# Vision transformer layer on one core: the first loads split over two issuing engines with a semaphore per use, and the second embedding in a PSUM bank of its own

## The chip, the cores and the metric

The kernel runs on one core of a Trainium2 chip. The metric is the time of one execution on the device in microseconds (us). The engines named here are TensorE (PE), VectorE (DVE), ScalarE (ACT), GpSimd (POOL) and SyncE (SP); 16 DMA engines of the core move data between HBM and SBUF.

## The reference, cut to what matters

```python
h = embed(x)                       # 32 images, 96x96x3, patches 16x16 -> 36 tokens + 1 class token, width 256
h = h + layernorm(attention(layernorm(h)))   # 16 heads of 16, causal within an image, biases, gamma, beta
# switch feed-forward: each token goes to the one of 8 experts with the highest probability
p = softmax(layernorm(h) @ switch_w + switch_b)
h = h + max(p) * (gelu(t @ w1[e] + b1[e]) @ w2[e] + b2[e])   # t = layernorm(h), e = argmax(p), 256 -> 1024 -> 256
```

There are 32 x 37 = 1184 token rows, all float32.

## The kernel before

The token phase takes the images in 11 groups (GROUPS) of three, so one group is T = 111 token rows on 111 partitions. The expert phase follows it and works on blocks of 32 rows of one expert. Each engine has its own program; semaphores tie them together. In the token phase all engines run `step(t, ...)` for t = 0 to 11, a software pipeline: in step t, PE embeds group t, projects and scores group t - 1, weighs the values of group t - 2, and routes group t - 4.

What matters here is the beginning. Step 0 on PE is `embed(0)` and `embed(1)` (12 matmuls each, line L768, both into the left half of PSUM bank 4, called `p_h`), then `turn_normed(0)` (L779), which transposes the normalised rows of group 0 with the identity matrix. Step 1 on PE is, in order: a wait for `qk_loaded`, `project_qk(0)` (16 matmuls, L789), a wait for `attn_loaded` and for `dve_ready` 8, `project_v(0)` (L800), `keep_clock` (12 matmuls for nothing, L751), `score(0, 0)` (L812 adds the causal mask, L816 multiplies q by k), `turn_normed(1)`, the transposition of b1 (L924), and `score(0, 1)`.

Step 0 on DVE adds two tables for the embedding (L1284, after `embed_loaded`), adds the sum to the embedding of group 0 (`embed_rows`, L1068), takes mean and variance (L1057, L1063); POOL makes the inverse deviation from them (L432, L435), DVE normalises (`normalize`, L1082), PE transposes (L779), and ACT copies the result to SBUF (`copy_normedT`, L627). Then DVE does `embed_rows(1)` and its moments, waits for `qk_loaded`, and prepares: `next_slot`, the masks cast to bf16 (L1219), and the biases of q and k (L1220, L1222). In step 1 it adds the bias to the values (`copy_values`, L1112) and finds the maxima of the scores (L1106). ACT copies q and k out of PSUM (L589, L593) and takes the softmax (L616).

All first loads are issued by SP, one after the other, in this order. One row of a transfer is one contiguous run in one partition. Sizes are KB of 1024 bytes; the last columns say which semaphore a transfer counts on, before and after.

| transfer | rows x bytes | KB | before | after |
|---|---|---|---|---|
| patches 0 | 128 x 2664 | 333 | `patches_loaded` | the same, SP |
| w_embed, 3 pieces | 3 x 128 x 2048 | 768 | `w_embed_loaded` 0 to 2 | the same, SP |
| position | 111 x 1024 | 111 | `embed_loaded` | `embed_loaded`, ACT |
| first_row | 111 x 1024 | 111 | `embed_loaded` | `embed_loaded`, ACT |
| identity | 128 x 512 | 64 | `embed_loaded` | `ident_loaded`, ACT |
| patches 1 | 128 x 2664 | 333 | `second_patches_loaded` | the same, SP |
| w_qk | 128 x 4096 | 512 | `qk_loaded` | `w_qk_loaded`, SP |
| b_qk | 128 x 16 | 2 | `qk_loaded` | `table_loaded`, ACT |
| table | 128 x 912 | 114 | `qk_loaded` | `table_loaded`, ACT |
| masks | 111 x 3176 | 344.3 | `qk_loaded` | `masks_loaded`, SP after rows4 |
| w_v | 128 x 2048 | 256 | `attn_loaded` | `w_v_loaded`, SP before rows4 |
| rows4 (bv, bo, gamma, beta) | 128 x 4096 | 512 | `attn_loaded` | `rows4_loaded`, SP |
| w_o | 128 x 2048 | 256 | `attn_loaded` | `attn_loaded`, SP |
| w_switch, b_switch, b1 | 3 x 128 x 64, 32, 256 | 44 | `attn_loaded` | `attn_loaded`, ACT |
| ids (a clear in HBM) | 16 x 2400 | 37.5 | `ids_cleared` | the same, SP |

After these SP goes on with the patches of group 2 (once `embed(1)` has ended) and with the expert weights, 16 transfers of 1024 KB (128 x 8192 bytes each), spread over the token phase.

## Time and profile before

| what | value |
|---|---|
| time before, median of 3 runs | 309.41 us (308.07 to 311.54) |
| the profiled execution | 310.24 us, of which the span from first to last instruction is 308.3 us |
| mean granted TensorE clock of the profiled execution | 0.910 |
| PE busy | 259.5 us (84% of the span) |
| DVE, ACT, POOL busy | 179.1, 178.1, 104.9 us |
| TensorE clock at its lower level in the beginning | in the profile's windows from 16 to 26 us, see the rows |

A row of the profile's timeline has the start in us, the duration in us, the engine, the line of the kernel, the instruction, the tiles, and in brackets the idle time before it with what ended it. SPq, ACT or POOLq before a DMA means the instruction that issues it. The granted clock is a share of full speed: 1.00 is 2.4 GHz, 0.50 is 1.2 GHz.

### The profile page before, as it was taken

Reading aid. Unit: us, or ns where it says so; the run is one execution under the profiler, and the core shown is the slowest. Engines: PE = TensorE matmul, PEld = TensorE weight load, DVE = VectorE, ACT = ScalarE, POOL = GpSimd, SP = SyncE. Lnnn points to the kernel's source line nnn. Section 1 sums busy time; section 2 is a strip of 40 time slices with the busy share of each in tenths; the row PEclk is TensorE's granted clock in tenths of the full one; section 3 lists DMA queues with packets and bytes.
Section 4 is the critical chain, followed back from the end, with each engine's and each line's share of the span. In section 5 each row is a group of like instructions: output and inputs, shape, how many; then the busy total and the mean of one; then the engine's idle time right before and its main releaser. Section 6 shows DMA issues by size and latency. Waiting matters only on the chain.

```text
span 308.3 us, 7554 instructions
## 1 busy us (share of the span) xinstructions
PE 259.5 (84%) x2505; PEld 178.0 (58%) x2505; DVE 179.1 (58%) x510; ACT 178.1 (58%) x597; POOL 104.9 (34%) x133
## 2 busy tenths in 40 slices
PE   8549999999999999999877319088999999999950
PEld 7347777878778787787655218023454455545420
DVE  1223366586766867668674481434777777776640
ACT  1006876878868788687882121054766666666420
POOL 0110202205133151431513531556366666652120
PEclk9969999999999999999995555679999999999995
DMA  7791747467154262710100121678777888786100
GB/s 218 240 320 46 284 186 306 171 285 206 26 195 127 86 202 57 299 35 2 30 19 16 31 51 16 187 240 272 236 214 275 259 253 272 251 247 237 37 17 17
DMA packets 17713, 49.87 MB, mean 162 GB/s; under 512 B 2986, under 2 KB 3528, under 8 KB 15628
## 3 DMA queue, kind: packets, MB, share of 16 engines
q1 hardware_dynamic: 13452, 37.82, 36.2%
q0 software_dynamic: 4224, 11.58, 12.6%
q8 instruction: 20, 0.33, 0.5%
q14 instruction: 17, 0.14, 0.2%
HBM read 45.38 MB, written 4.03 MB: 160 GB/s over the span
## 4 chain that ended last, share of the span: by engine, by line
PE 61%; DMA 16%; ACT 10%; issue 4%; DVE 3%; POOL 2%; SPq 1%; POOLq 0%; DVEq 0%; ACTq 0%
PE bank L989 13%; PE bank L1008 12%; ACT arena L616 9%; PE bank L789 6%; PE bank L768 5%; DMA arena<-in_masks_dram 4%; PE bank L816 4%; DMA arena<-in_patches_dram 3%; PE bank L1020 3%; PE bank L825 3%; PE bank L849 3%; PE bank L800 3%; DMA ids_dram<-token_ids,slot 3%; PE bank L857 2%; PE bank L812 2%
## 5 line engine op out<-in xcount | busy, mean ns | idle before, releaser
L616 ACT ACTIVATE arena<-bank,top 111x111 f32<-111x111 f32 x176 | 59.5, 387 | 15.8 <-DVE top L1106 15.8
L989 PE MATMUL bank<-expert_weights,arena 128*32 x88 | 41.8, 618 | 2.1 <-ACT arena L710 1.2
L616 ACT ACTIVATION_READ_ACCUMULATOR arena<-bank,top 111x1 f32 x176 | 42.4, 241 | 0.0
L1008 PE MATMUL bank<-arena 128*32 128x256 f32 x528 | 42.2, 381 | 0.0
L989 PE MATMUL bank<-arena 128*32 128x512 f32 x264 | 42.0, 619 | 0.0
L1008 PE MATMUL bank<-expert_weights,arena 128*32 x176 | 41.7, 381 | 0.1
L466 POOL DMA_INDIRECT ids_dram<-token_ids,slot x11 | 16.4, 1492 | 69.3 <-DVE slot L1193 40.8
L695 ACT ACTIVATE arena<-expert_weights 128x1024 f32 x22 | 23.2, 1057 | 24.1 <-PE bank L989 13.2
L1106 DVE TENSOR_REDUCE top<-bank 111x4 f32<-111x444 f32 x44 | 25.2, 614 | 8.2 <-PE bank L816 8.2
L768 PE MATMUL bank<-arena 128*111 128x256 f32 x120 | 29.2, 395 | 0.5 <-DMA arena<-in_patches_dram 0.5
L1008 PEld LDWEIGHTS bank<-expert_weights,arena 128*32 128x32 f32 x176 | 18.5, 110 | 19.3 <-issue 8.2
L702 ACT ACTIVATE arena<-expert_weights 128x1024 f32 x22 | 23.1, 1055 | 9.7 <-PE bank L1008 9.7
L1396 DVE COPY arena<-expert_weights 128x1024 f32 x22 | 16.2, 738 | 18.6 <-PE bank L1008 18.6
L789 PE MATMUL bank<-arena 128*128 128x111 f32 x176 | 23.3, 290 | 4.2 <-DMA arena<-in_masks_dram 4.2
L989 PEld LDWEIGHTS bank<-expert_weights,arena 128*32 128x32 f32 x88 | 9.6, 113 | 26.3 <-issue 24.9
L789 PEld LDWEIGHTS bank<-arena 128*128 128x128 f32 x176 | 22.2, 205 | 4.4 <-DMA arena<-in_masks_dram 4.4
L768 PEld LDWEIGHTS bank<-arena 128*111 128x111 f32 x120 | 21.1, 182 | 5.7 <-issue 0.9
L825 PE MATMUL bank<-ident,arena 111*111 111x111 f32 x176 | 21.7, 270 | 2.6 <-ACT arena L616 2.5
L825 PEld LDWEIGHTS bank<-ident,arena 111*111 111x111 f32 x176 | 20.1, 180 | 4.7 <-ACT arena L616 3.7
L1407 DVE TENSOR_TENSOR arena<-bank,arena 128x512 f32<-128x512 f32 x22 | 15.1, 684 | 12.9 <-PE bank L989 10.0
L1390 DVE COPY arena<-expert_weights 128x1024 f32 x22 | 15.4, 705 | 11.7 <-issue 8.8
L816 PE MATMUL bank<-arena 32*111 32x222 f32 x176 | 22.2, 368 | 0.0
(126 smaller groups left out, 524.4 us busy)
## 6 DMA issues: line engine op xcount, KB each, us to landing
expert_weights<-in_experts_dram SPq DMA_DIRECT2D x16, 1024.0 KB, 7.9
arena<-in_experts_dram SPq DMA_DIRECT2D x22, 512.0 KB, 4.5
arena<-in_patches_dram SPq DMA_DIRECT2D x10, 333.0 KB, 5.6
rows_dram<-arena SPq DMA_DIRECT2D x11, 222.9 KB
arena<-in_w_embed_dram SPq DMA_DIRECT2D x3, 256.0 KB, 3.9
arena<-in_w_qk_dram SPq DMA_DIRECT2D x1, 512.0 KB
arena<-in_rows_dram SPq DMA_DIRECT2D x1, 512.0 KB, 5.1
arena<-in_masks_dram SPq DMA_DIRECT2D x1, 344.3 KB
```

The costliest lines, as they stand in the source:

```text
L466: nc.gpsimd.indirect_dma_start(ids_dram[:, :], slots, token_ids[0:T, g:g + 1], None) \
L616: ins = nc.scalar.activation(probs[0:T, n * T:(n + 1) * T], scores[r][0:T, j * T:(j + 1) * T], ACT.Exp, bias=top[0:T, n:n + 1], accum_out= ...
L695: nc.scalar.activation(w1_half(w1_strip[2], half), w1_half(w1_of(e), half), ACT.Copy) \
L702: nc.scalar.activation(w2_half(w2_strip[2], half), w2_half(w2_of(e), half), ACT.Copy) \
L768: ins = mm(p_h, pixels[:, k * T:(k + 1) * T], w_embed_sb[:, k * EMBED:(k + 1) * EMBED], start=(k == 0), stop=(k == KP - 1))
L789: ins = mm((p_q if m < 2 else p_k)[:, m % 2 * T:(m % 2 + 1) * T], w_qk_sb[:, (k * 4 + m) * P:(k * 4 + m + 1) * P], normedT[:, k * T:(k + 1 ...
L816: ins = mm(scores[r][0:T, two], qT[32 * r:32 * r + 32, c * T:(c + 1) * T], kT[32 * r:32 * r + 32, two], start=False, stop=True, skip_group ...
L825: ins = turn(scores[r][0:T, j * T:(j + 1) * T], probs[0:T, n * T:(n + 1) * T], ident[0:T, 0:T])
L989: ins = mm(p_hidden[half][rows_of(strip), :], xT[:, k * P + strip * STRIP:k * P + (strip + 1) * STRIP], w1, start=(k == 0), stop=(k == KE ...
L1008: ins = mm(p_ffn[q % 2][rows_of(strip), 0:EMBED], hT[:, f * P + strip * STRIP:f * P + (strip + 1) * STRIP], w2, start=(f == 0), stop=(f == ...
L1106: v.tensor_reduce(top[0:T, 4 * r:4 * r + 4], scores[r][0:T, 0:4 * T].rearrange("p (j s) -> p j s", s=T), AX.X, ALU.max, negate=True).then_ ...
L1396: v.tensor_copy(w2_half(w2_strip[1], half), w2_half(w2_of(e1), half)).then_inc(w2_copied[1], 1)
```

## The change

Eight of the first loads are issued by ACT at the head of its program (position, first_row, identity, b_qk, table, w_switch, b_switch, b1) and no longer by SP. On SP the order becomes patches 0, the three pieces of w_embed, patches 1, w_qk, w_v, rows4, masks, w_o, ids. The three common semaphores become seven, and each engine waits for the one of what it uses next. The cast of the masks moves on DVE from the preparations of step 1 to behind `copy_values(0)`, with a wait for `masks_loaded`; PE waits for it (`dve_ready` 8) just ahead of `score(0, 0)`. On PE `turn_normed(1)` moves ahead of `keep_clock` and `score(0, 0)`, and the wait for `attn_loaded` moves to just ahead of the transposition of b1. `embed(1)` writes to bank 7 and no longer waits for `hidden_made` 1, which said that DVE had emptied the shared place; `keep_clock` writes to bank 7 too, in other columns.

```diff
--- before.py
+++ after.py
@@ -211,8 +211,10 @@
 
         EMBED_PIECES = 3
         w_embed_loaded = [sem(f"w_embed_loaded_{i}") for i in range(EMBED_PIECES)]
-        embed_loaded, qk_loaded, attn_loaded, ffn_loaded = (
-            sem("embed_loaded"), sem("qk_loaded"), sem("attn_loaded"), sem("ffn_loaded"))
+        embed_loaded, ident_loaded, table_loaded, w_qk_loaded, w_v_loaded, rows4_loaded, masks_loaded = (
+            sem("embed_loaded"), sem("ident_loaded"), sem("table_loaded"), sem("w_qk_loaded"), sem("w_v_loaded"),
+            sem("rows4_loaded"), sem("masks_loaded"))
+        attn_loaded, ffn_loaded = sem("attn_loaded"), sem("ffn_loaded")
         second_patches_loaded = sem("second_patches_loaded")
         patches_loaded, embedded, hidden_made = sem("patches_loaded"), sem("embedded"), sem("hidden_made")
         dve_ready = sem("dve_ready")
@@ -260,7 +262,7 @@
         b1_dram = nc.dram_tensor("b1_dram", (EXPERTS, HIDDEN), f32).ap()
         b2_table = b2.rearrange("p (e n) -> (p e) n", n=EMBED)
 
-        EMBED_LOADS, QK_LOADS, ATTN_LOADS = 3, 4, 6
+        EMBED_LOADS, TABLE_LOADS, ATTN_LOADS = 2, 2, 4
         WEIGHT_LOADS = 16
         ROUTE_STEPS = 6
         SOURCE_READY, TABLE_READY = 15, 19
@@ -271,6 +273,9 @@
         def hidden_of(g):
             return hidden[0:T, ds(g % IN_FLIGHT * EMBED, EMBED)]
 
+        def p_h_of(g):
+            return bank[7][0:T, 0:EMBED] if g == 1 else p_h
+
         def head_of(n):
 
             r, j = n // 4, n % 4
@@ -336,16 +341,12 @@
             for i in range(EMBED_PIECES):
                 piece = slice(i * KP * EMBED // EMBED_PIECES, (i + 1) * KP * EMBED // EMBED_PIECES)
                 sp.dma_start(w_embed_sb[:, piece], w_embed[:, piece]).then_inc(w_embed_loaded[i], 16)
-            sp.dma_start(position_sb[0:T, :], position).then_inc(embed_loaded, 16)
-            sp.dma_start(first_row_sb[0:T, :], first_row).then_inc(embed_loaded, 16)
-            sp.dma_start(ident[:, :], identity).then_inc(embed_loaded, 16)
             sp.dma_start(second_patches, patches[1, :, :]).then_inc(second_patches_loaded, 16)
-            for dst, src in ((w_qk_sb, w_qk), (b_qk_sb, b_qk), (tab, table)):
-                sp.dma_start(dst[:, :], src).then_inc(qk_loaded, 16)
-            sp.dma_start(big[0:T, 0:masks_sb.shape[1]], masks).then_inc(qk_loaded, 16)
-            for dst, src in ((w_v_sb, w_v), (rows4_sb, rows4), (w_o_sb, w_o), (w_switch_sb, w_switch),
-                             (b_switch_sb, b_switch), (b1_sb, b1)):
-                sp.dma_start(dst[:, :], src).then_inc(attn_loaded, 16)
+            sp.dma_start(w_qk_sb, w_qk).then_inc(w_qk_loaded, 16)
+            sp.dma_start(w_v_sb, w_v).then_inc(w_v_loaded, 16)
+            sp.dma_start(rows4_sb, rows4).then_inc(rows4_loaded, 16)
+            sp.dma_start(big[0:T, 0:masks_sb.shape[1]], masks).then_inc(masks_loaded, 16)
+            sp.dma_start(w_o_sb, w_o).then_inc(attn_loaded, 16)
 
             sp.dma_start(ids_dram, no_ids).then_inc(ids_cleared, 16)
 
@@ -469,8 +470,8 @@
             def step(t, place):
                 inverse_deviations(t)
                 if t == 1:
-                    pool.wait_ge(qk_loaded, 16 * QK_LOADS)
-                    pool.wait_ge(attn_loaded, 16 * ATTN_LOADS)
+                    pool.wait_ge(table_loaded, 16 * TABLE_LOADS)
+                    pool.wait_ge(rows4_loaded, 16)
                 if t == 4:
                     pool.wait_ge(ids_cleared, 16)
                     pool.wait_ge(constants_made, 6)
@@ -579,6 +580,14 @@
 
         @block.scalar
         def _(act):
+            act.dma_start(position_sb[0:T, :], position).then_inc(embed_loaded, 16)
+            act.dma_start(first_row_sb[0:T, :], first_row).then_inc(embed_loaded, 16)
+            act.dma_start(ident[:, :], identity).then_inc(ident_loaded, 16)
+            for dst, src in ((b_qk_sb, b_qk), (tab, table)):
+                act.dma_start(dst[:, :], src).then_inc(table_loaded, 16)
+            for dst, src in ((w_switch_sb, w_switch), (b_switch_sb, b_switch), (b1_sb, b1)):
+                act.dma_start(dst[:, :], src).then_inc(attn_loaded, 16)
+
             def copy_q_and_k(g):
 
                 act.wait_ge(k_made, g + 1)
@@ -649,8 +658,8 @@
 
             def step(t, place):
                 if isinstance(t, int) and t == 1:
-                    act.wait_ge(qk_loaded, 16 * QK_LOADS)
-                    act.wait_ge(dve_ready, 8)
+                    act.wait_ge(table_loaded, 16 * TABLE_LOADS)
+                    act.wait_ge(dve_ready, 7)
                 if runs(t, 2):
                     copy_probsT(t - 2)
                 if runs(t, 1):
@@ -748,11 +757,11 @@
 
             def keep_clock(products, tile=ident):
                 for _ in range(products):
-                    mm(bank[6][:, 0:P], tile[:, 0:P], tile[:, 0:P], start=True, stop=True)
+                    mm(bank[7][:, 384:384 + P], tile[:, 0:P], tile[:, 0:P], start=True, stop=True)
 
             def embed(g):
 
-                second = isinstance(g, int) and g == 1
+                second = g == 1
                 if second:
                     pe.wait_ge(second_patches_loaded, 16)
                 else:
@@ -760,12 +769,11 @@
                 pixels = second_patches if second else patch_sb
                 if later(g, 2):
                     pe.wait_ge(v_copied, g - 1)
-                if later(g):
                     pe.wait_ge(hidden_made, g)
                 for k in range(KP):
                     if isinstance(g, int) and g == 0 and k % (KP // EMBED_PIECES) == 0:
                         pe.wait_ge(w_embed_loaded[k // (KP // EMBED_PIECES)], 16)
-                    ins = mm(p_h, pixels[:, k * T:(k + 1) * T], w_embed_sb[:, k * EMBED:(k + 1) * EMBED],
+                    ins = mm(p_h_of(g), pixels[:, k * T:(k + 1) * T], w_embed_sb[:, k * EMBED:(k + 1) * EMBED],
                              start=(k == 0), stop=(k == KP - 1))
                 ins.then_inc(embedded, 1)
 
@@ -888,9 +896,9 @@
                     embed(t)
                 if isinstance(t, int) and t == 0:
                     embed(1)
-                    pe.wait_ge(embed_loaded, 16 * EMBED_LOADS)
-                if isinstance(t, int) and t == 1:
-                    pe.wait_ge(qk_loaded, 16 * QK_LOADS)
+                    pe.wait_ge(ident_loaded, 16)
+                if t == 1:
+                    pe.wait_ge(w_qk_loaded, 16)
 
 
                 alone = isinstance(t, int) and t == GROUPS
@@ -902,8 +910,7 @@
                 if runs(t, 1) and not alone:
                     project_qk(t - 1)
                 if isinstance(t, int) and t == 1:
-                    pe.wait_ge(attn_loaded, 16 * ATTN_LOADS)
-                    pe.wait_ge(dve_ready, 8)
+                    pe.wait_ge(w_v_loaded, 16)
                 if runs(t, 2):
                     weigh(t - 2, 1 - place)
                 if runs(t, 1) and not alone:
@@ -911,16 +918,17 @@
                 if runs(t, 2):
                     turn_inverse(t - 2)
                 early = isinstance(t, int) and t == 1
+                if runs(t, 0):
+                    turn_normed(t)
                 if early:
                     keep_clock(WAIT_PRODUCTS)
-                if runs(t, 0) and not early:
-                    turn_normed(t)
+                    pe.wait_ge(dve_ready, 8)
                 if runs(t, 4):
                     turn_normed2(t - 4, place, t - 4)
                 if runs(t, 1):
                     score(t - 1, 0)
                 if early:
-                    turn_normed(t)
+                    pe.wait_ge(attn_loaded, 16 * ATTN_LOADS)
                     turn(p_b1, b1_sb[:, :], ident[:, :]).then_inc(b1_turn, 1)
                 if runs(t, 4):
                     route(t - 4)
@@ -1065,7 +1073,7 @@
             def embed_rows(g):
 
                 dve.wait_ge(embedded, g + 1)
-                v.tensor_tensor(hidden_of(g), p_h, position_sb[0:T, :], ALU.add) \
+                v.tensor_tensor(hidden_of(g), p_h_of(g), position_sb[0:T, :], ALU.add) \
                     .then_inc(hidden_made, 1)
 
             def inverse_deviations(t):
@@ -1214,9 +1222,8 @@
                 if runs(t, 0):
                     a_row_moments(t)
                 if isinstance(t, int) and t == 1:
-                    dve.wait_ge(qk_loaded, 16 * QK_LOADS)
+                    dve.wait_ge(table_loaded, 16 * TABLE_LOADS)
                     v.tensor_copy(next_slot[:, :], col("first_slot")).then_inc(dve_ready, 1)
-                    v.tensor_copy(masks_sb[0:T, :], big[0:T, 0:masks_sb.shape[1]]).then_inc(dve_ready, 1)
                     v.tensor_scalar(q_bias[:, :], b_qk_sb[:, 0:KE], SCALE, None, ALU.mult).then_inc(dve_ready, 1)
                     for parity, name in enumerate(("even", "odd")):
                         v.tensor_scalar(k_bias[:, KE * parity:KE * (parity + 1)], b_qk_sb[:, KE:2 * KE],
@@ -1227,9 +1234,12 @@
                 if runs(t, 4):
                     normalize2(t - 4, place)
                 if runs(t, 1):
-                    if isinstance(t, int) and t == 1:
-                        dve.wait_ge(attn_loaded, 16 * ATTN_LOADS)
+                    if t == 1:
+                        dve.wait_ge(rows4_loaded, 16)
                     copy_values(t - 1, place)
+                    if t == 1:
+                        dve.wait_ge(masks_loaded, 16)
+                        v.tensor_copy(masks_sb[0:T, :], big[0:T, 0:masks_sb.shape[1]]).then_inc(dve_ready, 1)
                 if runs(t, 3):
                     add_residual(t - 3)
                 if runs(t, 2):
```

## Rows read from the trace of the kernel before

**Rows 1.** The page: the chain that ended last, by engine.

```profile
PE 61%; DMA 16%; ACT 10%; issue 4%; DVE 3%; POOL 2%; SPq 1%; POOLq 0%; DVEq 0%; ACTq 0%
```

**Rows 2.** Chain of waits in time, 0 to 80 us (start, duration, what).

```profile
5.64 13.85 DMA arena<-in_masks_dram
...
19.53 3.76 PE bank L789 x16
23.29 1.30 PE bank L800 x4
24.59 1.34 PE bank L751 x12
25.93 0.38 PE bank L812 x2
...
27.98 5.44 ACT arena L616 x32
```

**Rows 3.** Timeline, 0 to 45 us, the rows of the first two steps.

```profile
0.74 1.28 ACT L627 ACT_TABLE_LOAD   x1 [0.74 <-PEq L1531]
...
5.04 3.72 PE L768 MATMUL bank<-arena 128*111 128x256 f32 x12
...
10.16 0.43 SPq L348 DMA_DIRECT2D b_sb<-in_b_dram  x1
...
11.02 0.43 DVE L1284 TENSOR_TENSOR arena<-arena 111x256 f32<-111x256 f32 x1 [9.05 <-DMA ident<-in_identity_dram]
...
12.02 2.43 PEld L768 LDWEIGHTS bank<-arena,expert_weights 128*111 128x111 f32 x12 [3.67 <-DMA expert_weights<-in_patches_dram]
...
14.99 0.38 PE L779 MATMUL bank<-ident,arena 111*128 111x111 f32 x2
...
15.41 0.36 ACT L627 ACTIVATE arena<-bank 128x222 f32<-128x222 f32 x1 [13.38 <-PE bank L779]
...
19.59 0.57 DVE L1219 CAST arena<-arena 111x794 bf16<-111x794 f32 x1
...
24.71 0.43 DVE L1112 TENSOR_TENSOR arena<-bank,arena 111x256 f32<-111x256 f32 x1 [3.90 <-PE bank L800]
...
33.94 1.95 PE L789 MATMUL bank<-arena 128*128 128x111 f32 x16
```

**Rows 4.** DMA issues, 0 to 20 us (KB each, median us from issue to landing).

```profile
expert_weights<-in_patches_dram SPq DMA_DIRECT2D x1, 333.0 KB, 8.0
...
b_sb<-in_b_dram SPq DMA_DIRECT2D x1, 32.0 KB, 12.4
```

**Rows 5.** Windows of the beginning (busy time by engine, clock, DMA share).

```profile
core 0: us, PE busy (x) PEld busy (x) DVE busy (x) ACT busy (x) POOL busy (x), PEclk, DMA share, GB/s
0.00:2.00 2.00, 0.54 (x2) 0.54 (x3) 0.99 (x4) 1.25 (x1) 0.20 (x4) 1.00 0.14 23
...
16.00:18.00 2.00, 0.00 (x0) 0.00 (x0) 0.18 (x1) 0.00 (x0) 1.12 (x2) 0.81 1.04 271
18.00:20.00 2.00, 0.47 (x2) 0.47 (x3) 0.49 (x2) 0.00 (x0) 0.00 (x0) 0.50 1.00 329
...
24.00:26.00 2.00, 2.00 (x17) 1.83 (x15) 0.43 (x1) 1.35 (x5) 0.00 (x0) 0.99 0.20 82
```

**Rows 6.** DMA from 14.8 to 15.6 us (packets, bytes, share of 16 engines).

```profile
DMA packets 19, 0.06 MB, mean 75 GB/s; under 512 B 0, under 2 KB 0, under 8 KB 19
...
q1 hardware_dynamic: 19, 0.06, 19.5%
```

**Rows 7.** DMA with two queues at work, 250.5 to 251.5 us.

```profile
q0 software_dynamic: 80, 0.25, 64.9%
q1 hardware_dynamic: 64, 0.11, 29.4%
```

**Rows 8.** DMA with two queues at work, 234 to 235 us.

```profile
q0 software_dynamic: 77, 0.22, 58.0%
q1 hardware_dynamic: 85, 0.15, 39.5%
```

## The prediction

> **What bounds the kernel now.** I read the page's chain first: PE holds 61% of it and DMA 16% [rows 1]. The edit touches only the first loads and the first two steps, so I went on with the same chain in time. There one piece stands out: from 5.64 us the chain is the landing of the masks, 13.85 us, until 19.49; then q and k are projected (3.76), v (1.30), 12 matmuls are done for nothing (1.34), and the first scores start at 25.93, which lead to the softmax at 27.98 [rows 2]. The kernel thus waits for loads until 19.5 us. After that it is a pipeline, and a shift of the first scores should shift the end by as much. The number to forecast is when `score(0, 0)` starts, against 25.93.
>
> The timeline shows what else came late. DVE began the embedding of group 0 (L1284) at 11.02, after 9.05 us of waiting for the third transfer of `embed_loaded`; from there L1082, L779 and the copy L627 end at 15.41 + 0.36 = 15.77, that is 4.75 us later [rows 3]. PE had finished `embed(0)` at 5.04 + 3.72 = 8.76; it started `embed(1)` at 12.02, when the patches of group 1 had landed at 3.74 + 8.0 = 11.74 [rows 3, 4].
>
> Why did 0.3 MB of masks take until 19.5? From 14.8 to 15.6 us the queue moved 19 packets, all of the size of masks rows or weight rows, and took 19.5% of 16 engines: three engines' worth, with the other 13 idle [rows 6]. 111 = 3 x 37: the transfers with 111 rows go over three engines, and if these are always the same three, each of them carries (111 + 111 + 344.3)/3 = 188.8 KB more, beside a sixteenth of the 3194 KB (up to b1) in 128 rows, 199.6 KB. That is 388.4 KB = 397.7 kB. b1, the last of them, was issued at 10.16 and landed 12.4 later, at 22.56 [rows 3, 4]; movement began at about 1.7 (a share of 0.14 in the first 2 us is 0.28 us of all engines [rows 5]). So the three move 397.7/20.8 = 19.1 kB per us. Tested on other landings, the masks (321.7 KB = 329.4 kB up to their end) come out at 1.7 + 17.2 = 18.9, true 19.5; patches 1 (167.6 KB = 171.6 kB) at 10.7, true 11.7; and identity (146.8 KB = 150.3 kB) at 9.6, true 11.0. I add 0.6 to 1.4 us to what this rule gives. The page "DMA: Bandwidth & Descriptors" of the Trainium skill (section "Why a DMA increments its semaphore by 16 and not by 1") says that such a DMA runs on the largest number of engines up to 16 that divides its rows, the lowest-numbered ones; the share of 19.5% agrees with it, and that the three are the same ones no row shows directly.
>
> **The change part by part.** The bytes do not change, and the three engines have work without a gap up to 22.5 us. What changes is which bytes come first.
>
> Two issuing engines. SP issues eight transfers fewer, ACT eight more; one takes 0.43 us [rows 3], 3.5 us in all at the head of ACT, whose first copy starts at 15.41 [rows 3]: free. If ACT's table load (0.74 + 1.28) goes first [rows 3], its queue starts at 2.0, else at 0.7.
>
> position and first_row on a queue of their own. This is the crux: on the three engines 74 rows of ACT now compete with SP's queue. How an engine shares itself between two queues shows in the expert phase, where two queues overlap: 80 packets of one and 64 of the other in 1 us, 77 and 85 in another, while their shares of time are 64.9% to 29.4% and 58.0% to 39.5% [rows 7, 8]. So it goes packet by packet, about one for one, and not by time. On the loads of the beginning a packet is a row (19 packets are 0.06 MB, 3.2 kB each [rows 6]). Then, before the last row of first_row moves, 74 rows of SP move on the same engine: patches 0 (8 rows, 20.8 KB), w_embed (24, 48), patches 1 (8, 20.8), w_qk (8, 32), w_v (8, 16), rows4 (8, 32) and 10 rows of the masks (31), 200.6 KB; with 74 KB of its own that is 274.6 KB = 281.2 kB, 14.7 us, so 16.4 plus 0.6 to 1.4 = 17.0 to 17.8. If ACT's queue starts 1.3 us later, first_row lands up to 1.6 later, 19.4. I take 17.8, the overlap of both, in place of 11.02. The small 1 KB rows thus lose to SP's rows, three times as long.
>
> From there the known chain: + 4.75 gives the copy at 22.55 and `project_qk(0)` at 22.6 in place of 19.53. PE would have nothing between `embed(1)`, now some 9.7 to 12.5, and L779 at 21.7. Before, it sat idle from 14.99 + 0.38 to 19.53, the granted clock went to 0.81 and then 0.50 in the windows from 16 to 20 us, and came back to 0.99 in the window from 24 [rows 3, 5]; so I take the lower level again, 3.76 and not the 1.95 of the next group [rows 2, 3]. PE then does v (1.30), `turn_normed(1)`, which is new ahead of the scores (0.35; L779 takes 0.38), and the 12 matmuls (1.34). The first scores start 22.6 - 19.53 + 0.35 = 3.4 us later, at 29.3.
>
> What lies under this at no cost. `embed(0)`'s last piece of weights has 32 KB of ACT's rows ahead of it on the three engines, 1.7 us; `embed(0)` ends at 9.3 to 10.5, covered by the wait to 17.8, costing up to 1.7 without it. The masks' cast (0.57) used to hide behind L789 and now stands behind `copy_values(0)` (0.43) [rows 3]: v is made at 22.6 + 3.76 + 1.30 = 27.7, the cast ends at 28.7, before PE has done its 12 matmuls at 29.3; without that cover it costs 1.0. The masks: SP's 284.4 KB up to their end and all of ACT's 88 make 372.4 KB = 381.4 kB, 19.9 us, so 22.2 to 23.0, early enough. b1 is last on ACT's queue and alternates with weight rows of 8 KB: 25.5 to 30, wanted after `score(0, 0)` at 30.7; if it came later PE would wait there ahead of `score(0, 1)`. POOL's step 1 waits only for the table and rows4. Bank 7: PE's 3.3 us of idle ahead of `embed(1)` ended with the patches [rows 3], so the other bank only lets it follow an earlier landing, and normalising group 0 ends last anyway: nothing.
>
> Sum: + 3.4 us on the profiled 310.24. The median of the three runs is 0.8 lower, 309.41; I forecast 309.4 + 3.4 = 312.8. With PE at the upper level all through, 1.8 less; with first_row at 19.4, 1.6 more: 311.0 to 314.4.
>
> **The rivals.**
>
> The queues share by time or by transfer, and the change does what it says. For it: in rows 7 and 8 one queue's packets are made by software and may come in dribs, so one for one there may be chance. Then ACT's 74 KB are through when SP has moved about as much: 151.6 kB, 7.9 us, 9.6 plus 0.6 to 1.4 = 10.2 to 11.0, as before; the copy stays at 15.8, w_qk is there by some 14, and q and k are projected at full clock, 15.8 to 17.8, copied by 20, v and the 12 matmuls done by 20.5. Now the masks end last: 22.2 to 23.0, cast 0.57, `score(0, 0)` at 22.8 to 23.6 in place of 25.93: 2.3 to 3.1 us faster, 306.3 to 307.1, and up to 1 us less gain if the clock falls in PE's wait. It decides where first_row lands before about 14.5.
>
> The engine drains a block of one queue before it turns to the other. On the three engines ACT's first 74 rows then need five or six turns, with a transfer of SP (8 rows) in each: patches 0, w_embed, patches 1, w_qk and w_v, 137.6 KB, with 74 KB 216.7 kB, 11.3 us: 13.6 to 14.4. The table needs three turns more and meets rows4 and the masks: 370 KB, 379 kB, 19.8 us, 22.1 to 22.9. It then ends last in place of the masks of before (19.5), but delays only the biases for the copies of q and k, which end at 24.5 to 25.3; scores at 24.8 to 25.7, 0.2 to 1.1 faster, 308.3 to 309.2. This is what the same page of the Trainium skill states (section "Queues, rings and completion order"): whole packets of 9 to 17 descriptors from one ring before the next. Rows 7 and 8 speak against it in count, but don't show the order within one engine. The page also says (section "Issuing engines are not separate DMA queues") that issuing from several engines saves only the time of issuing; the issue rows, 0.43 us each against landings of 8 and 12 us, agree.
>
> **How the numbers follow.** Chances: row by row 0.60 (312.8), by time or transfer 0.27 (306.3 to 308.1), by block 0.13 (308.3 to 309.2). Anything within 1% of before, 306.3 to 312.5, is no change that this kernel's measurement can tell. Row by row lies above that in two cases of three, 0.40; the rest of it (0.20), most of the second case (0.13) and the third are within 1%, 0.46; faster by over 1% is half of the second case, 0.14. The range that holds 8 in 10 leaves out the ends of the first and second case: 306.7 to 314.6. The first case's own range is 311.0 to 314.4.
>
> **What the profile of the changed kernel would show.** L1284 starts at 17 to 19.4 and waits for first_row; L779 follows 4 us later; L789 x16 takes about 3.8 us from 22.6; L812 starts near 29. A start of L1284 near 11, or L789 at 1.95 us, would make me wrong, and then L812 follows the cast at about 23. If L1284 starts at 14 and q's copy L589 waits for the table, it is the third case. The expert phase should be unchanged; if it isn't, my rule that a shift at the start shifts the end fails.

## The result and the profile after

The changed kernel takes 308.02 us (median of 20 runs, 305.29 to 310.3) against 309.86 us before (20 runs, 307.55 to 315.42): ratio 0.9944, 95% interval 0.9917 to 0.9971. Medians are of all runs, while the ratios leave out runs over 1.5% above the fastest of the same kernel. It is faster by 1.7 us, 0.6%, where I forecast 312.8 and a range from 306.7 to 314.6. The time is inside the range; the sign is not the one forecast.

First the head of the page of the changed kernel and its clock row (40 slices of 7.7 us).

```profile
span 306.5 us, 7554 instructions
...
PEclk9779999999999999999985556579999999999995
```

The chain of the changed kernel in time, to be read beside [rows 2]:

```profile
5.23 17.42 DMA arena<-in_masks_dram
22.68 0.59 DVE arena L1242
...
23.31 0.58 PE bank L820 x2
...
25.54 5.47 ACT arena L625 x32
```

In this profile the masks are still what the chain waits for, and now they land at 22.65 us, 3.2 us later than before, for they were put behind w_v and rows4 and share their engines with ACT's loads. But what has to follow is short: their cast, and then the first scores at 23.31 in place of 25.93. Before, the projections of q, k and v stood behind them too. A second profile of the same kernel (after_repeat, below) has the masks at 21.6 us; there they are not in the chain.

The timeline of the changed kernel, to be read beside [rows 3]:

```profile
0.75 0.56 ACTq L583 DMA_DIRECT2D arena<-in_position_dram  x1
...
5.15 1.28 ACT L636 ACT_TABLE_LOAD   x1 [5.15 <-issue]
...
8.43 4.21 PE L776 MATMUL bank<-arena 128*111 128x256 f32 x12 [3.51 <-DMA arena<-in_w_embed_dram]
10.65 0.43 DVE L1294 TENSOR_TENSOR arena<-arena 111x256 f32<-111x256 f32 x1 [8.67 <-DMA arena<-in_first_row_dram]
...
12.48 2.75 PE L776 MATMUL bank<-arena,expert_weights 128*111 128x256 f32 x12
...
16.26 0.38 PE L787 MATMUL bank<-ident,arena 111*128 111x111 f32 x2 [1.03 <-DVE arena L1090]
...
16.68 0.36 ACT L636 ACTIVATE arena<-bank 128x222 f32<-128x222 f32 x1 [10.25 <-PE bank L787]
...
17.18 2.90 PE L797 MATMUL bank<-arena 128*128 128x111 f32 x16 [0.54 <-ACT arena L636]
...
22.68 0.58 DVE L1242 CAST arena<-arena 111x794 bf16<-111x794 f32 x1 [0.43 <-DMA arena<-in_masks_dram]
...
23.31 0.58 PE L820 MATMUL bank<-arena 111*111 111x444 bf16 x2
```

ACT issues its first load at 0.75, and its table load comes after all eight issues (5.15). Three rows answer my steps. DVE's L1294 starts at 10.65, not 17.8: first_row was not late. `embed(0)` (L776, the first) starts at 8.43, not 5.04: here w_embed was late. And `project_qk(0)` starts at 17.18 and takes 2.90, before the masks land. The issues and landings of the DMA of the changed kernel, beside [rows 4], say the same of w_embed; its three pieces took 3.9 us before (a median, as is the 8.0 here).

```profile
arena<-in_w_embed_dram SPq DMA_DIRECT2D x3, 256.0 KB, 8.0
...
expert_weights<-in_patches_dram SPq DMA_DIRECT2D x1, 333.0 KB, 8.8
```

PE sat idle from 4.9 to 8.4 us, which the kernel before did not; the windows show the clock at its lower level right after, and `embed(0)` takes 4.21 us (columns as in [rows 5]).

```profile
6.00:8.00 2.00, 0.00 (x0) 0.00 (x0) 0.00 (x0) 0.43 (x1) 0.00 (x0) 0.96 1.09 311
8.00:10.00 2.00, 1.57 (x4) 1.25 (x5) 0.00 (x0) 0.00 (x0) 0.00 (x0) 0.50 1.06 317
10.00:12.00 2.00, 2.00 (x8) 1.53 (x7) 0.43 (x1) 0.00 (x0) 0.00 (x0) 0.68 1.06 373
...
18.00:20.00 2.00, 2.00 (x12) 2.00 (x12) 0.81 (x1) 0.00 (x0) 1.58 (x2) 0.52 1.02 239
```

Where did the gain go? The first and the last of the 44 matmuls that add the causal mask stand in the line view of both kernels, the changed one first:

```profile
L820 PE MATMUL bank<-arena x44: 348/351/395, 23.3 to 153.3; 111*111 111x444 bf16 x44
```

```profile
L812 PE MATMUL bank<-arena x44: 348/351/396, 25.8 to 155.9; 111*111 111x444 bf16 x44
```

The first is 2.5 us earlier, and so is the last: the token phase hands a shift on unchanged. The profiled spans differ by 1.8 (306.5 against 308.3), the medians by 1.84. The rest is lost behind the last score, where the span has 153.2 us against 152.4 before; the second profile of the changed kernel has 152.3 there, so a difference of this size need not be the change's.

### The profile page after: what moved, and what is told of

It reads as the page before. It is cut to its first block, busy times and chain, and to the rows that moved or that the text cites. A ratio compares the mean times of both kernels' runs of the same rounds, so it can differ in the third digit from the quotient of the medians.

```text
span 306.5 us, 7554 instructions
## 1 busy us (share of the span) xinstructions
PE 259.2 (85%) x2505; PEld 177.1 (58%) x2505; DVE 179.7 (59%) x510; ACT 178.0 (58%) x597; POOL 104.5 (34%) x133
## 4 chain that ended last, share of the span: by engine, by line
PE 60%; DMA 17%; ACT 10%; issue 4%; DVE 3%; POOL 2%; SPq 1%; POOLq 0%; DVEq 0%; ACTq 0%
PE bank L997 13%; PE bank L1016 12%; ACT arena L625 9%; DMA arena<-in_masks_dram 6%; PE bank L776 5%; PE bank L797 5%; PE bank L824 4%; DMA arena<-in_patches_dram 3%; PE bank L1028 3%; PE bank L833 3%; PE bank L857 3%; DMA ids_dram<-token_ids,slot 3%; PE bank L808 3%; PE bank L865 2%; DMA arena<-in_experts_dram 2%
## 5 line engine op out<-in xcount | busy, mean ns | idle before, releaser
L704 ACT ACTIVATE arena<-expert_weights 128x1024 f32 x22 | 23.2, 1057 | 24.6 <-PE bank L997 14.1
L776 PE MATMUL bank<-arena 128*111 128x256 f32 x120 | 29.7, 399 | 3.9 <-DMA arena<-in_w_embed_dram 3.5
L1016 PEld LDWEIGHTS bank<-expert_weights,arena 128*32 128x32 f32 x176 | 18.4, 110 | 19.5 <-issue 8.3
L776 PEld LDWEIGHTS bank<-arena 128*111 128x111 f32 x120 | 21.2, 184 | 9.5 <-issue 4.5
L433 POOL TENSOR_SCALAR var_eps<-moments 111x3 f32<-111x3 f32 x15 | 3.6, 242 | 56.8 <-DVE moments L1071 55.7
L797 PE MATMUL bank<-arena 128*128 128x111 f32 x176 | 22.5, 283 | 0.5 <-ACT arena L636 0.5
L824 PE MATMUL bank<-arena 32*111 32x222 f32 x176 | 22.2, 368 | 0.0
## 6 DMA issues: line engine op xcount, KB each, us to landing
arena<-in_rows_dram SPq DMA_DIRECT2D x1, 512.0 KB, 10.7
```

Of the source, the lines that this page charges most:

```text
L704: nc.scalar.activation(w1_half(w1_strip[2], half), w1_half(w1_of(e), half), ACT.Copy) \
L776: ins = mm(p_h_of(g), pixels[:, k * T:(k + 1) * T], w_embed_sb[:, k * EMBED:(k + 1) * EMBED], start=(k == 0), stop=(k == KP - 1))
L797: ins = mm((p_q if m < 2 else p_k)[:, m % 2 * T:(m % 2 + 1) * T], w_qk_sb[:, (k * 4 + m) * P:(k * 4 + m + 1) * P], normedT[:, k * T:(k + 1 ...
L824: ins = mm(scores[r][0:T, two], qT[32 * r:32 * r + 32, c * T:(c + 1) * T], kT[32 * r:32 * r + 32, two], start=False, stop=True, skip_group ...
L1016: ins = mm(p_ffn[q % 2][rows_of(strip), 0:EMBED], hT[:, f * P + strip * STRIP:f * P + (strip + 1) * STRIP], w2, start=(f == 0), stop=(f == ...
```

## Experiments

Ratios are to the kernel before, measured beside each on the same chip, with their 95% intervals. "First scores" is the start of the first matmul of `score(0, 0)` in the profile.

| kernel | first_row used | first scores | last scores | median us | ratio |
|---|---|---|---|---|---|
| before | 11.02 | 25.8 | 155.9 | 309.86 | 1 |
| changed | 10.65 | 23.3 | 153.3 | 308.02 | 0.9944 (0.9917 to 0.9971) |
| after_repeat | 10.70 | 22.7 | 153.0 | 308.65 | 0.9942 (0.9913 to 0.9972) |
| after_act_2us | 16.75 | 28.8 | 159.1 | 314.16 | 1.0113 (1.0076 to 1.0150) |
| after_pair_late | 23.27 | 35.4 | 165.6 | 320.62 | 1.0364 (1.0292 to 1.0437) |
| after_one_bank | 11.19 | 23.2 | 153.3 | 307.32 | 0.9945 (0.9910 to 0.9981) |
| after_pair_sp | 12.52 | 23.2 | 153.4 | 309.06 | 1.0003 (0.9964 to 1.0043) |
| pair_sp_repeat | 11.74 | 22.5 | 152.8 | 310.00 | 0.9986 (0.9952 to 1.0020) |
| sp_new_order | 11.16 | 23.0 | 153.2 | 310.41 | 1.0017 (0.9958 to 1.0077) |
| sp_old_order | 11.27 | 22.1 | 152.3 | 307.86 | 0.9940 (0.9899 to 0.9981) |
| after_masks112 | 10.34 | 22.8 | 152.9 | 307.68 | 0.9973 (0.9940 to 1.0007) |
| after_all112 | 5.54 | 17.0 | 147.2 | 303.60 | 0.9807 (0.9768 to 0.9847) |
| before_all112 | 7.77 | 18.3 | 148.4 | 304.82 | 0.9827 (0.9784 to 0.9871) |
| sp_old_112 | 7.71 | 17.2 | 147.3 | 302.89 | 0.9755 (0.9706 to 0.9803) |

### Is the sharing of an engine one for one?

after_pair_late fills SP's queue first.

```diff
         @block.scalar
         def _(act):
+            act.wait_ge(patches_loaded, 16)
             act.dma_start(position_sb[0:T, :], position).then_inc(embed_loaded, 16)
```

> The changed kernel, but ACT issues its eight loads only after the patches of group 0 have landed (about 4.8 us), when SP's queue is full on every engine. It shows how one DMA engine divides itself between two full queues; the landing of first_row is read from the start of L1295 (DVE adds the two tables). Row by row, one for one (the rule of my prediction): 74 rows of SP, the masks among them, move beside the 74 of ACT, first_row lands at 21.5 to 23.5 us, and the kernel is 2 to 3% slower than before. Equal shares of time: 15 to 16.5 us, about 0.3% slower to 0.5% faster than before. ACT's rows first, or in large blocks: 11 to 13 us, ratio 0.993 to 0.998.

Its timeline: `embed(1)` runs at 8.46, so SP's loads are early, and then DVE waits for first_row until 23.27.

```profile
8.46 2.75 PE L777 MATMUL bank<-arena,expert_weights 128*111 128x256 f32 x12
...
23.27 0.43 DVE L1295 TENSOR_TENSOR arena<-arena 111x256 f32<-111x256 f32 x1 [21.30 <-DMA arena<-in_first_row_dram]
```

The queues in its window from 12 to 16 us (packets, MB, share of 16 engines; q1 is SP's, q10 ACT's):

```profile
q1 hardware_dynamic: 231, 0.97, 93.7%
q10 hardware_dynamic: 63, 0.05, 5.3%
```

The trace keeps the size of each packet. Of ACT's 63 in these 4 us 45 are rows of 1 kB of position and first_row, and beside them 49 rows of the masks start, both on the three engines alone; over the whole passage of the masks, 10.5 to 20.2 us, it is 120 against 111. So it is one row of SP for one of ACT, as in [rows 7] and [rows 8]. The order of the starts tells how the turns go. From 15 to 19 us there are 41 of each, and they repeat one pattern for most of it (A, M, A, A, M, M, with A for ACT and M for masks), three of each in some 0.29 us. A masks row takes 0.22 us there, too long for an engine to do two in a round: each engine takes single rows in turn. The landing of first_row (23.2 us, 21.5 to 23.5 expected) speaks for the rule of the prediction. The ratio, 1.036, is above the 1.02 to 1.03 expected, with an interval that reaches down to 1.029. Equal time and ACT first fall, and so does my third case, the block. The Trainium skill (page "DMA: Bandwidth & Descriptors", section "Queues, rings and completion order") has an engine drain a packet of about 9 to 17 descriptors from one queue before it turns to the next; the rows of this run don't agree, and they decide here.

### Then why was first_row not late in the changed kernel?

after_act_2us delays ACT's issues from 0.75 to 2.0 us and changes nothing else.

```diff
         @block.scalar
         def _(act):
+            act.wait_ge(dve_ready, 2)
             act.dma_start(position_sb[0:T, :], position).then_inc(embed_loaded, 16)
```

> The changed kernel, but ACT issues its eight loads only when DVE has done its two memsets, at 2.0 us in place of 0.75; SP has by then issued patches 0 and two pieces of w_embed. One for one between full queues is shown by after_pair_late. Theory, head start: in the changed kernel ACT's rows went first because they were issued before SP had rows to set against them on the three engines; with 1.3 us of delay SP's rows are there first, w_embed lands at 5 to 7 us as in the kernel before, and first_row lands behind one SP row for each of its own, at 17 to 19.5 us: the first scores at 28 to 31, ratio 1.005 to 1.018. Rival, the order does not hang on 1.3 us (blocks, or a preference for ACT): L1295 starts at 11 to 13.5, ratio 0.993 to 1.0.

```profile
5.04 3.71 PE L777 MATMUL bank<-arena 128*111 128x256 f32 x12
...
9.88 2.84 PE L777 MATMUL bank<-arena,expert_weights 128*111 128x256 f32 x12 [1.12 <-DMA expert_weights<-in_patches_dram]
...
16.75 0.43 DVE L1295 TENSOR_TENSOR arena<-arena 111x256 f32<-111x256 f32 x1 [14.77 <-DMA arena<-in_first_row_dram]
...
20.72 0.60 PE L788 MATMUL bank<-ident,arena 111*128 111x111 f32 x2 [8.00 <-DVE arena L1091]
...
21.86 3.72 PE L798 MATMUL bank<-arena 128*128 128x111 f32 x16 [0.54 <-ACT arena L637]
...
28.81 0.54 PE L821 MATMUL bank<-arena 111*111 111x444 bf16 x2
```

This is the kernel that I had forecast, step by step: w_embed early, first_row used at 16.75 (17.0 to 17.8), L788 4.0 later, `project_qk(0)` in 3.72 at the lower clock, the first scores at 28.8 (29.3), and 1.0113 of the time before, where 312.8 against 309.41 is 1.011. By bytes: at 19.1 kB/us from 1.7 us, and 0.8 us for the landing, the three engines had moved 265 KB each when first_row was there, 74 of ACT and 191 of SP; the rule asks for 200.6. In the changed kernel the same sum at 10.65 gives 152 KB, 74 and 78: patches 0 and w_embed (68.8 KB), 32 rows of SP for 74 of ACT. So ACT's rows had a start of some 40 rows, and 1.3 us of delay takes it away.

The packets and landings show where the start comes from. In the changed kernel 141 of ACT's 222 rows of 1 kB, 47 on each engine, have started by 6.0 us, 103 of them from 4 to 6 us. By then SP has moved its 8 rows of patches 0 on the three engines (landed at 4.9), and the first piece of w_embed, issued at 1.20, has landed on 13 engines by 5.9 but on these three only at 8.2 to 8.3. In after_act_2us 38 rows of ACT have started by 6.0, and the same piece is complete at 4.5. What holds w_embed back on the three engines behind rows issued at 0.75 and 1.34 is open.

### What each part of the change gives

sp_new_order and sp_old_order let SP issue everything, with the semaphores, waits and PE order of the changed kernel; the first has the new order of transfers, the second the old one (masks ahead of w_v and rows4). From the edit of the second:

```diff
+            sp.dma_start(position_sb[0:T, :], position).then_inc(embed_loaded, 16)
...
+            sp.dma_start(big[0:T, 0:masks_sb.shape[1]], masks).then_inc(masks_loaded, 16)
             sp.dma_start(w_v_sb, w_v).then_inc(w_v_loaded, 16)
...
-            act.dma_start(position_sb[0:T, :], position).then_inc(embed_loaded, 16)
```

> The changed kernel's semaphores and waits, with every first load issued by SP in the order of the kernel before (masks ahead of w_v and rows4). Theory: project_qk(0) starts at 15.9 and not at 19.5, at the upper clock; w_v lands last of what PE needs, at 21 us, so project_v starts there and the first scores at 23.6 to 24.3, 1.5 to 2.2 us earlier than before: ratio 0.993 to 0.996. So the semaphore per use alone gives most of the gain. Rival: without the new order or the second queue the waits give nothing, 0.999 to 1.001.

> The changed kernel with every first load issued by SP alone, in the order of use: patches 0, w_embed, position, first_row, identity, patches 1, w_qk, b_qk, table, w_v, rows4, masks, w_o, w_switch, b_switch, b1. Theory, masks bound: the second issuing engine gives nothing. Masks land at 22.0 to 22.7, the embedding of group 0 is as early as in the kernel before (L1294 at 11, first copy at 15.8), and the first scores start at 22.7 to 23.3: ratio 0.991 to 0.995. Rival, the second issuing engine is what gains: ratio 0.999 to 1.004.

sp_old_order has its first scores at 22.1, earlier than I expected (w_v did not hold `project_v`, which ran at 19.46), and 0.9940: a semaphore for each use, with the waits moved, gives as much as the whole change. sp_new_order has its first scores at 23.0, as expected, but 1.0017, and its interval (from 0.9958) just leaves out the expected 0.991 to 0.995. The masks are not what its scores wait for: they landed at 20.9. Its chain is this.

```profile
12.09 5.47 PE bank L775 x12
...
21.41 0.41 PE bank L786 x2
21.82 1.35 PE bank L759 x12
```

`embed(1)` at the lower clock, then the normalising of group 1, its transposition (L786), which the change put ahead of the first scores, and the 12 matmuls of `keep_clock`. The chain of after_pair_sp below is the same, and that of after_repeat has `embed(0)`, 5.45 us at the lower clock, in place of the masks, and `keep_clock` too. So behind the masks stands a second path of nearly the same length, and a load that lands earlier soon gains nothing.

The profile of sp_new_order also shows one thing that no other has: in the expert phase the granted clock falls once.

```profile
209.00:212.00 3.00, 1.01 (x12) 0.30 (x12) 1.39 (x2) 1.06 (x1) 0.32 (x1) 1.00 0.73 262
212.00:216.00 4.00, 4.00 (x39) 1.71 (x32) 1.29 (x2) 1.06 (x1) 2.50 (x3) 0.58 0.70 207
216.00:219.00 3.00, 3.00 (x44) 1.89 (x39) 1.29 (x2) 1.94 (x3) 0.56 (x2) 1.00 0.82 285
```

PE was busy 1.01 of 3 us in the first window, and in the next the mean of 0.58 means the lower level for most of it. The changed kernel in the same two stretches:

```profile
209.00:212.00 3.00, 1.66 (x16) 0.57 (x20) 1.05 (x2) 0.77 (x1) 0.93 (x1) 1.00 0.68 225
212.00:216.00 4.00, 4.00 (x62) 2.57 (x58) 2.75 (x4) 2.85 (x4) 2.13 (x3) 1.00 0.78 263
```

There PE was busier and kept the upper level. The fall goes with the long end of that one profile (156.7 us of span behind the last score, against 153.2 in the changed kernel and 152.4 before). The six runs lie in two groups: three at 311.8 to 312.5 us, the profiled one among them, with a mean granted clock of 0.909 to 0.912, and three at 307.9 to 309.0 with 0.917 to 0.921. The same fall may be what parts them, but only one run has a profile; the group of short runs alone is at 0.9955 of the time before, near what I expected. Why some runs with this order of loads fall is open.

after_one_bank puts the second embedding back in bank 4.

```diff
-            return bank[7][0:T, 0:EMBED] if g == 1 else p_h
+            return p_h
...
+                if later(g):
                     pe.wait_ge(hidden_made, g)
```

> The changed kernel with the second embedding back in bank 4 behind the wait for hidden_made 1. Theory: embed(1) starts at 13.2 and not 12.5 us and ends at 16.0; group 0 is normalised at 16.1 in any case and the masks land at 22.6, so the first scores stay at 23.3: ratio to before 0.991 to 0.997. Rival: the own bank carries part of the gain; then the scores come 0.5 us or more later.

0.9945 and first scores at 23.2: the bank gives nothing, as the prediction had it.

after_pair_sp lets SP issue position and first_row, between w_embed and patches 1; ACT keeps the other six. pair_sp_repeat is the same kernel beside the changed one again.

```diff
+            sp.dma_start(position_sb[0:T, :], position).then_inc(embed_loaded, 16)
+            sp.dma_start(first_row_sb[0:T, :], first_row).then_inc(embed_loaded, 16)
...
-            act.dma_start(position_sb[0:T, :], position).then_inc(embed_loaded, 16)
-            act.dma_start(first_row_sb[0:T, :], first_row).then_inc(embed_loaded, 16)
```

> The changed kernel with position and first_row issued by SP again, between w_embed and the patches of group 1; the other six stay with ACT. Theory, masks bound: w_embed lands as early as in the kernel before, embed(0) ends near 8.8 and not 12.6 us, the first copy of normalised rows ends near 15.8 and not 17.0, but the masks still land at 22.2 to 22.8 and the first scores start at 22.7 to 23.4: no difference to the changed kernel, ratio to before 0.991 to 0.997. Rival, the late embedding still costs something in the changed kernel: then this one is 1 us or more faster, under 0.991.

> The changed kernel again, beside the next one, on one chip. Theory: the first scores at 23.3, 2.5 us earlier than before, and the last at 153.3; ratio 0.991 to 0.997. It also tells how much the expert phase varies from one profile to the next with the same instructions: 95 to 99 us from its first matmul to its last, by where the clock falls.

> The version with position and first_row on SP, again. Its first scores were as early as the changed kernel's (23.2) and its ratio was 1.000 with the changed kernel at 0.994. Theory, variation of the expert phase: token phase as before, the ratio of this run falls by 0.003 or more towards 0.994, and the two kernels of this call differ by less than 0.5%. Rival, something after the token phase is slower each time: ratio 0.998 to 1.002 again, and the profile shows a stretch after the last score that is over 1 us longer than in the changed kernel of this call.

In the profiles the token phase is as early as the changed kernel's in both (first scores 23.2 and 22.5), but the ratios are 1.0003 and 0.9986, while the changed kernel repeats at 0.9942 to three digits. Of the two theories for the repeat, the rival came out on both its signs: the ratio stayed within 0.998 to 1.002, and behind the last score the profile has 153.5 us, 1.2 more than the changed kernel measured beside it (152.3). Neither sign is strong. The first profile of after_pair_sp has 152.0 there and the first of the changed kernel 153.2, and the two profiled runs of this version (307.23 and 308.46 us) lie 1.5 us or more under their medians, so they don't show what a usual run loses. The second ratio is 0.0044 above the changed kernel's beside it, just inside the 0.5% that I allowed, and the intervals overlap; the first stands 0.0058 above after_one_bank's. That the version is some 0.5% slower than the changed kernel is suggested by this and not shown; what would cost it is open.

### The three engines

The last four kernels take away what [rows 6] showed. One more row is loaded (a copy of the last, never read), which makes 112 = 16 x 7.

```diff
-            sp.dma_start(big[0:T, 0:masks_sb.shape[1]], masks).then_inc(masks_loaded, 16)
+            sp.dma_start(big[0:T + 1, 0:masks_sb.shape[1]], masks).then_inc(masks_loaded, 16)
...
+    def one_more(a):
+        return np.concatenate([a, a[-1:]])
...
-        "table": tab, "identity": eye, "masks": masks,
+        "table": tab, "identity": eye, "masks": one_more(masks),
```

after_masks112 has this alone; after_all112, before_all112 and sp_old_112 (sp_old_order with it) have the same for position and first_row.

> The changed kernel with only the masks padded to 112 rows, so that they go over 16 engines; position and first_row keep 111 rows. Theory: the masks land before 16 us in place of 22.7; the next that is late is the embedding of group 0, whose weights land behind the 74 rows of position and first_row on three engines (8.4 us): the copies of q and k end at 22.1, the first scores start at 22.2 to 22.6, only 0.7 to 1.1 us earlier than in the changed kernel: ratio to before 0.988 to 0.993. Rival, the masks were the whole cost of the three engines: ratio as with all three padded, 0.981.

> The changed kernel with position, first_row and masks padded from 111 to 112 rows (one more row is loaded and never read). Theory, three engines: the 111-row transfers go over three engines and 112 = 16 x 7 rows go over all 16. Then nothing is late: masks and b1 land by 15 us in place of 22.7, and the first scores (L820) start when q and k are copied, at 18 to 19.5 us in place of 23.3; 3.8 to 5 us less than the changed kernel, 0.978 to 0.983 of the kernel before. Rival, bytes: what bounds the beginning is the sum of bytes over the shared path; 3 KB more change nothing, the masks land at 22 to 23 us, and the ratio stays 0.994.

> The kernel before with the same three transfers padded to 112 rows. Theory, three engines: identity lands near 7 us, masks near 11, b1 near 14; project_qk(0) starts near 13.2 and the first scores near 17.5 in place of 25.8; 7 to 8.5 us less than before, ratio 0.972 to 0.977, as fast as or faster than the padded changed kernel: the order and the split then have nothing left to give. Rival, bytes: as before, 0.998 to 1.002. Rival, the split itself matters: the padded changed kernel is faster than this one by about 2 us.

> All loads issued by SP in the old order, with the changed kernel's semaphores and waits, and position, first_row and masks with 112 rows. Theory: with the three-engine queues gone neither the second issuing engine nor the order has anything left to give but the start of the embedding: first scores at 16.8 to 17.8 us (17.0 with ACT issuing too, 18.3 with the old semaphores), ratio 0.979 to 0.984. Rival, ACT's issuing matters once the queues are level: ratio above 0.985.

The timeline of after_all112, and under it that of sp_old_112:

```profile
5.41 2.81 PE L776 MATMUL bank<-arena 128*111 128x256 f32 x12 [0.16 <-DMA arena<-in_w_embed_dram]
5.54 0.43 DVE L1294 TENSOR_TENSOR arena<-arena 111x256 f32<-111x256 f32 x1 [3.56 <-DMA arena<-in_first_row_dram]
...
12.76 2.01 PE L797 MATMUL bank<-arena 128*128 128x111 f32 x16 [0.54 <-ACT arena L636]
...
17.03 0.54 PE L820 MATMUL bank<-arena 111*111 111x444 bf16 x2
```

```profile
7.71 0.43 DVE L1293 TENSOR_TENSOR arena<-arena 111x256 f32<-111x256 f32 x1 [5.73 <-DMA arena<-in_first_row_dram]
...
12.94 2.01 PE L796 MATMUL bank<-arena 128*128 128x111 f32 x16 [0.54 <-ACT arena L635]
...
17.20 0.54 PE L819 MATMUL bank<-arena 111*111 111x444 bf16 x2
```

With the same bytes plus 5 KB, the first piece of w_embed and first_row both land by 5.5 us (the third piece at 7.0, against 10.7 in the changed kernel), and the first scores come at 17.0: 8.7 us earlier than before, and earlier than the 18 to 19.5 expected. "The bytes bound the beginning" falls. In the landings a load of 111 rows comes in on three engines, one of 112 or 128 rows on 16.

The kernel before with nothing but one more row in the three loads is at 0.9827, three times the gain of the whole change but less than the 0.972 to 0.977 that I expected: its scores come at 18.3, not 17.5, for `project_v` waits until 15.9 for b1, the last load of the common semaphore. The issuing by ACT adds nothing to a kernel without the three-engine loads (sp_old_112 at 0.9755, below its expected 0.979 to 0.984, and after_all112 at 0.9807 have first scores at 17.2 and 17.0; the intervals overlap). sp_old_112, a median of 302.89 us, is the fastest of all.

With the masks alone they land at 16.8, and the first scores still come at 22.8, later than the 22.2 to 22.6 expected: w_embed behind position and first_row on the three engines is the next that is late.

```profile
8.54 5.43 PE L776 MATMUL bank<-arena 128*111 128x256 f32 x12 [3.29 <-DMA arena<-in_w_embed_dram]
...
13.77 2.92 PE L776 MATMUL bank<-arena,expert_weights 128*111 128x256 f32 x12
```

`embed(0)`, from 8.54 us, took 5.43 us where `embed(1)` took 2.92 for the same 12 matmuls. That is the lower clock and not a wait: its pieces had landed by 10.6, and its matmuls start 0.43 us apart up to 13.3, those of `embed(1)` 0.21 to 0.22. The ratio, 0.9973, was expected at 0.988 to 0.993; the repeated changed kernel has the same `embed(0)` (5.43) and the same first scores (22.7), so the masks alone gave nothing that can be measured.

The token phase hands on every shift: in all 14 profiles the last scores are 130.0 to 130.3 us behind the first. The whole span keeps less of a gain: 7.1 of 8.7 us in after_all112 (308.3 to 301.2) and 6.0 of 7.5 in before_all112 (to 302.3). The missing 1.5 us lies behind the last score, where the span has 152.4 us in the kernel before and 154.0 and 153.9 in these two; why is open.

## Why the prediction was wrong

The step that failed is this one: "before the last row of first_row moves, 74 rows of SP move on the same engine". Only some 32 moved. The rule behind it, one for one between two queues, was right wherever both queues were full (after_pair_late); I applied it from the first row on, and the first 47 rows of ACT met little more than the 8 rows of patches 0 on each of the three engines, because w_embed's rows were not there yet. I had weighed when ACT's queue starts (0.7 or 2.0 us, by the table load) only as worth up to 1.6 us of landing. It was worth 6: at 0.75 first_row is used at 10.65, at 2.0 at 16.75, and the two kernels stand at 0.994 and 1.011. My forecast, as a ratio (312.8/309.41 = 1.011), is that of the second, within 0.1%. For the changed kernel it was inside the stated range only because that range reached down over the rivals.

A smaller term failed with it: I allowed up to 1.7 us for w_embed, and its pieces landed 3.6 to 4.4 us later than before.

**Right:** that the chain of the kernel before waits for the masks and that [rows 6] shows three engines, always the same (the kernels with 112 rows). That a shift of the first scores passes through the token phase unchanged. That q and k are projected at the lower clock if PE has stood idle (3.72 in after_act_2us). That the bank is worth nothing. That the masks would land at 22.2 to 23.0, with the cast behind `copy_values` (22.65 in this profile; 22.55 and 21.6 in after_one_bank and after_repeat, so the sum was near but not tight).

**The rival that came true** is the first, and by luck: it had the first scores at 22.8 to 23.6 (23.31) and 306.3 to 308.1 us (308.02). Its reason, sharing by time or by transfer, was wrong: first_row was early for ACT's head start. It also kept the copy of the normalised rows at 15.8; instead w_embed landed 4 us late and the copy ended at 17.04. In this profile that cost nothing because the masks came later still; in after_repeat it is what the scores wait for. And the time lies at the upper end of its range not for the reason given there, the clock in PE's wait ahead of the scores, but for the 0.8 us behind the last score.

**The third case** fell: the table did not end last (biases at 17.3, in the row order of DVE, well before the copies of q and k).

**What the change does** is therefore this: the second queue swaps one late load for another, the new order and the second queue together delay the masks by 3.2 us (the order alone by 2.1: 18.85 in sp_old_order, 20.94 in sp_new_order), and the separate semaphores let the projections of q, k and v (3.76 and 1.30 us [rows 2]) run ahead of them. Only the last is a gain, and sp_old_order has it without the rest.

**The chances.** I gave 0.14 to faster by over 1%, 0.46 to within 1%; the measured -0.6% lies in the second. The error was to let a coin between two start times pass as a small term of the sum.

## What to carry to other kernels

Before reordering loads, look for windows where the DMA share stands at a few sixteenths: a transfer whose row count no number near 16 divides (111 = 3 x 37) keeps a few engines busy, and what stands behind it on them is late; one more row in three loads made three versions of this kernel 1.4 to 1.9% faster. A wait on a semaphore that counts several loads costs the last of them, so count the loads of one use together and no others. And where two engines issue loads at the start, a microsecond of one's head start can decide which queue is served first, so measure each order on the chip rather than assume fair shares.

## What the runs showed of the hardware

A delay of 1.3 us in one engine's issues moved the landing of its loads by 6 us and the kernel from 0.994 to 1.011. Two full queues of SP and ACT shared an engine in turns of single rows, whatever the rows' sizes (1 kB against 3.2 kB; 120 rows against 111 in after_pair_late). Loads of 111 rows came in on three engines, those of 112 and 128 rows on 16. ACT's table load followed its eight DMA issues and ended at 6.4 us, long before its first use at 16.7. After PE had idled 3.5 us the changed kernel's profile shows 0.50 in the window from 8 to 10 us. after_masks112, with 3.3 us of idle, shows 1.00 there, but its matmuls, 0.43 us apart, ran at the lower level; its first record of the clock is at 14.1 us, and a window without a record reads 1.00. How long the lower level lasted differed between two profiles of the same kernel: `embed(0)` took 4.21 us in one and 5.43 in the other. In sp_new_order the clock fell once in the expert phase. Profiles whose last scores start within 0.2 us of each other (153.2 to 153.4) have spans from 305.3 (after_one_bank) to 309.9 us (sp_new_order); such falls may be a part of it.
